# Two high-low splits as single GpSimd instructions, and the last maximum reduction one place later on VectorE

## The chip, the cores and the metric

One Trainium2 chip, of which the kernel uses one core. The metric is the device time of one execution in microseconds. Five engines run their own instruction streams in order and meet only through semaphores: TensorE (PE, its weight loads PEld), VectorE (DVE), ScalarE (ACT), GpSimd (POOL) and SyncE (SP, which here only issues DMA transfers).

## The reference

One Flamingo block over 32 batches of 100 query rows, width 256, fp32: gated cross-attention with 16 heads of 16 over 1444 context rows, and after it a gated mixture of 12 experts of which each row takes 3.

```python
x = x + tanh(g_xattn[0]) * xattn(layernorm(x), ctx_2048, ...)
x = x + tanh(g_ffn[0]) * ffn(layernorm(x), ...)
# xattn: Q, K, V = linear(query), linear(ctx), linear(ctx); 16 heads of 16
#   scores = einsum('bhsd,bhtd->bhst', Q, K) / 4
#   softmax(scores) @ V, then the output matrix Wo
# ffn: softmax over 12 logits, top 3; per expert relu(x w1 + b1) w2 + b2, weighted;
#   times (1 - 0.8 * phi_mask), where phi comes of a small MLP on the pooled output
```

## The kernel before

The kernel has two phases, `attention` and `experts`. The change is in `attention` alone, which ends near 1680 us.

**Steps.** The attention phase is one software pipeline, written out by hand. Every engine runs a loop `for g in range(FIRST, LAST)` over steps. One step handles one tile of 128 context rows for V, and at the same time other stages of other batches; a batch has 12 tiles, so a new batch starts every 12 steps. `batch_at(g, offset)` gives the batch whose stage with that offset is due at step g, and `tile_at` the same with a tile. A batch's own steps are counted from its first V tile (step 0). Its maxima products come at steps 6 to 17, the final reduction of the maxima at 17 or 18, its exponentials at 20 to 31, its P·V products at 21 to 32, and its output, routing and scatter at 33 to 45. The stages of a batch that is two ahead or two behind fall in the same steps: step 40 of one batch (line 667 on VectorE, the softmax of the router, and lines 699 and 700) is step 16 of the batch two later, and step 43 (line 712) is its step 19.

**Context.** 512 columns of the context (420 in the last of the three chunks of a batch) come in by one transfer into `ctx_raw`, as two halves of 128 rows of the width. TensorE multiplies in the fp32r format, so GpSimd splits the chunk into `ctx_hi` (add of zero, rounded to fp32r) and `ctx_lo` (`ctx_raw` minus `ctx_hi`); this is `split`, at steps -4, 0 and 4 (modulo 12: 8, 0 and 4), lines 389 and 394. It waits for the transfer and until the V products of the chunk two before it are done, which frees the buffer; the first split of a batch so starts when the V products at step 19 of the batch two ahead end. K and V come out of three products each (hi·hi, hi·lo, lo·hi).

**Maxima.** Four times per step TensorE computes 100x512 scores without maximum into one of two banks `max_ps` (line 809), and VectorE reduces each to one column (line 569). `maxes(g, 0)` to `maxes(g, 3)` on VectorE have small operations of the other stages between them: what stands behind `maxes(g, 1)` (line 667), behind `maxes(g, 2)` (lines 699, 700, 712) and behind `maxes(g, 3)` (line 733: the low half of K; line 753: the statistics of the layernorm; line 764: the one-hot of the routing). The product n + 2 waits for the reduction n. From the 48 columns VectorE makes `neg_max` (line 726), TensorE transposes it ahead of its second score product of step 18 (line 890, job "nm"), ScalarE copies it (line 482), and SyncE writes it as a row of `q_stack`, which the scores of step 20 use.

**TensorE's order** in one step: scores 0, maxima 0, half of V, job "nm" when due, scores 1, maxima 1, K (at odd steps), P·V of two tiles (at even steps), scores 2, maxima 2, the other half of V, scores 3, maxima 3, other small jobs.

Of the kernel before, what the change touches and what calls it, by code (L numbers as in the profile page):

```python
# [21 lines left out]
F32 = mybir.dt.float32  # L22
# [3 lines left out]
ALU = mybir.AluOpType  # L26
ACT = mybir.ActivationFunctionType
AX = mybir.AxisListType
# [4 lines left out]
KD = D // 128  # L33
# [4 lines left out]
CW = [sum(TW[TPC * j:TPC * j + TPC]) for j in range(NC)]  # L38
NP = NH // 2
UH = 4  # L40
MAXES = NC * NH
# [12 lines left out]
AT_XQ, AT_MAX, AT_NEG, AT_SCORE, AT_PV, AT_POST = -5, 6, 18, 20, 21, 33  # L54
# [7 lines left out]
def batch_at(g, offset):  # L62

    return (g - offset) // NT if (g - offset) % NT == 0 and 0 <= g - offset < NT * B else None
# [14 lines left out]
SMALL_NO = {job: n for n, job in enumerate(job for g in range(FIRST, LAST) for job in small_jobs(g))}  # L79


def wait(eng, sem, value):

    if not isinstance(value, int) or value > 0:
        eng.wait_ge(sem, value)
# [15 lines left out]
def attention(nc, x, ctxT, g_xattn, wqT, bq, wkT, bk, wvT, bv, woT, bo, wr, br,  # L101
              xs, x1s, qd, counts):
    with ExitStack() as ctx:
# [32 lines left out]
        zero = sb("zero_col", [128, 1])  # L136

        ctx_raw = sb("ctx_raw", [128, KD, 128 * TPC])
        ctx_hi = sb("ctx_hi", [128, 2, KD, 128 * TPC], F32R)
        ctx_lo = sb("ctx_lo", [128, 2, KD, 128 * TPC], F32R)  # L140
# [17 lines left out]
        max_part = [sb(f"max_part{p}", [SQ, NH, NC]) for p in range(2)]  # L158
        neg_max = sb("neg_max", [SQ, NH])
# [51 lines left out]
        ctx_hi_ready = sem("ctx_hi_ready")  # L211
        ctx_split = sem("ctx_split")
# [6 lines left out]
        small_done = sem("small_done")  # L219
# [10 lines left out]
        max_read = sem("max_read")  # L230
        neg_max_ready = sem("neg_max_ready")
# [118 lines left out]
        @block.gpsimd  # L350
        def _(pool):
            pool.memset(zero[:], 0.0).then_inc(const_ready, 1)
            pool.memset(ident[:], 0.0).then_inc(pool_setup, 1)
            pool.wait_ge(pool_setup, 1)
            pool.affine_select(out=ident[:], in_=ident[:], compare_op=ALU.not_equal, fill=1.0, base=0,
                               pattern=[[-1, 128]], channel_multiplier=1).then_inc(const_ready, 1)
            pool.memset(half[:], -0.5).then_inc(const_ready, 1)
            pool.memset(eps[:], EPS).then_inc(const_ready, 1)
            pool.wait_ge(const_ready, 4)

            def constants():
                pool.memset(tri[:], 1.0).then_inc(pool_setup, 1)
                pool.memset(lower[:], 1.0).then_inc(pool_setup, 1)
                pool.memset(ones[:], 1.0).then_inc(const_ready, 1)
                pool.wait_ge(pool_setup, 3)

                pool.affine_select(out=tri[:], in_=tri[:], compare_op=ALU.is_gt, fill=0.0, base=0,
                                   pattern=[[1, SQ]], channel_multiplier=-1).then_inc(const_ready, 1)

                pool.affine_select(out=lower[:], in_=lower[:], compare_op=ALU.is_gt, fill=0.0, base=0,  # L370
                                   pattern=[[1, NE], [-1, NE]], channel_multiplier=0).then_inc(const_ready, 1)
                for e in range(NE):
                    pool.memset(base[:, e:e + 1], float(e * REGION)).then_inc(const_ready, 1)
                for k in range(TOPK):
                    pool.memset(kth[:, k, :], float(k)).then_inc(const_ready, 1)
                pool.iota(slots_i[:], pattern=[[0, TOPK], [0, NE]], base=1,
                          channel_multiplier=1).then_inc(const_ready, 1)
                pool.memset(counts[:], 0.0).then_inc(counted, 1)
                pool.wait_ge(counted, 1)

            def split(c):
                b, j = divmod(c, NC)

                wait(pool, ctx_in, 16 * (c + 1))

                wait(pool, v_done, TPC * (c - 1))
                parts = [(k, slice(s, s + CW[j] // 2)) for k in range(KD) for s in (0, CW[j] // 2)]
                for k, cols in parts:
                    ins = pool.tensor_tensor(ctx_hi[:, c % 2, k, cols], ctx_raw[:, k, cols],  # L389
                                             zero[:].broadcast_to([128, CW[j] // 2]), ALU.add)  # L390
                ins.then_inc(ctx_hi_ready, 1)
                wait(pool, ctx_hi_ready, c + 1)
                for k, cols in parts:
                    ins = pool.tensor_tensor(ctx_lo[:, c % 2, k, cols], ctx_raw[:, k, cols],  # L394
                                             ctx_hi[:, c % 2, k, cols].bitcast(F32), ALU.subtract)
                ins.then_inc(ctx_split, 1)

            n_own = [0]

            def inv_std(mv, rstd, ready):  # L400
                pool.tensor_tensor(rstd[:, 1:2], mv[:, 1:2], eps[:], ALU.add).then_inc(pool_own, 1)
                n_own[0] += 1
                pool.wait_ge(pool_own, n_own[0])
                pool.tensor_tensor(rstd[:, 0:1], rstd[:, 1:2], half[:], ALU.pow).then_inc(ready, 1)

            for g in range(FIRST, LAST):
                for j in range(NC):
                    b = batch_at(g, 4 * j - 4)
                    if b is not None:
                        split(NC * b + j)  # L410
                if g == FIRST + 1:
                    constants()
                b = batch_at(g, AT_XQ - 2)
                if b is not None:
                    wait(pool, mv1_ready, b + 1)
                    inv_std(mv1, rstd1, rstd1_ready)
                b = batch_at(g, AT_POST - 6)
                if b is not None:

                    wait(pool, res_loaded, 16 * (b + 1))  # L420
                    wait(pool, const_row_ready, 1)
                    pool.tensor_tensor(x_res[:], x_res[:], const_row[:], ALU.add).then_inc(xconst_ready, 1)
                b = batch_at(g, AT_POST + 3)
                if b is not None:
                    wait(pool, mv2_ready, b + 1)
                    inv_std(mv2, rstd2, rstd2_ready)
                b = batch_at(g, AT_POST + 12)
                if b is not None:

                    wait(pool, row_ready, b + 1)  # L430
                    pool.tensor_tensor(counts[:], counts[:], chosen[:], ALU.add).then_inc(counted, 1)
                    for k in range(TOPK):
                        pool.indirect_dma_start(
                            out=xs, out_offset=bass.IndirectOffsetOnAxis(ap=row_of[:, k:k + 1], axis=0),
                            in_=x_row[:], in_offset=None).then_inc(scattered, 16)
            pool.wait_ge(counted, B + 1)
            pool.wait_ge(scattered, 16 * TOPK * B)
# [91 lines left out]
        def _(dve):  # L529
# [33 lines left out]
            def maxes(g, c):  # L563
                b, s = tile_at(g, AT_MAX)
                if b is None:
                    return
                m, j, h = MAXES * b + UH * s + c, s // TPC, UH * (s % TPC) + c
                wait(dve, max_done, m + 1)
                dve.tensor_reduce(max_part[b % 2][:, h, j:j + 1], max_ps[m % 2][0:SQ, 0:CW[j]], AX.X,  # L569
                                  ALU.max).then_inc(max_read, 1)  # L570
# [11 lines left out]
            p_self = pr[:].unsqueeze(2).broadcast_to([SQ, NE, NE])  # L582

            for g in range(FIRST, LAST):
                maxes(g, 0)
                b = batch_at(g, AT_POST + 1)
                if b is not None:
# [8 lines left out]
                b = batch_at(g, AT_POST + 3)  # L596
# [7 lines left out]
                b = batch_at(g, AT_POST + 6)  # L604
# [3 lines left out]
                b = batch_at(g, AT_POST + 7)  # L608
# [3 lines left out]
                b = batch_at(g, AT_POST + 8)  # L612
# [3 lines left out]
                b = batch_at(g, AT_POST + 9)  # L616
# [8 lines left out]
                b = batch_at(g, AT_POST + 10)  # L625
# [5 lines left out]
                b = batch_at(g, AT_POST + 11)  # L631
# [7 lines left out]
                b = batch_at(g, AT_XQ + 2)  # L639
# [7 lines left out]
                b = batch_at(g, AT_POST + 3)  # L647
# [69 lines left out]
                    then_chain(dve.tensor_reduce(route[:], picked[:], AX.X, ALU.add))  # L717

                maxes(g, 3)
                b = batch_at(g + 1, AT_NEG)  # L720
                if b is not None:

                    wait(dve, max_read, MAXES * (b + 1))
                    if b > 0:
                        dve.wait_ge(small_done, SMALL_NO["nm", b - 1] + 1)
                    dve.tensor_reduce(neg_max[:], max_part[b % 2][:], AX.X, ALU.max,
                                      negate=True).then_inc(neg_max_ready, 1)
                for j in range(NC):
                    for o in range(KD):
                        b = batch_at(g, 4 * j + 2 * o - 1)  # L730
# [721 lines left out]
```

## Time and profile before

| | |
|---|---|
| median of 3 runs | 2282.05 us (2281.90 to 2284.89) |
| the profiled execution, its time | 2282.05 us |
| its span | 2280.3 us |
| TensorE busy | 2146.6 us, 94% |
| VectorE busy | 1414.3 us, 62% |
| ScalarE busy | 1162.3 us, 51% |
| GpSimd busy | 803.2 us, 35% |
| DMA, mean share of 16 engines | 345.06 MB moved, mean 151 GB/s |

Times in the profile are microseconds from the start of the span, durations of single instructions in groups are nanoseconds. A line number stands for the place in the kernel that issued the instruction. An engine is idle before an instruction when it waits; the profile names what ended that idle time. Instructions of one engine overlap a little at their ends.

### The profile page before, as it was taken

The page shows a single profiled execution, that of the slowest core. Times are in us where ns is not written, and L with a number is a line of the kernel's source. Part 1 is how long each engine was busy: PE and PEld are TensorE (multiplying, and loading weights), DVE is VectorE, ACT ScalarE, POOL GpSimd, SP SyncE. Part 2 cuts the span into 40 slices and gives each one's busy share as a digit, 9 for nine tenths or more (in the row PEclk, how much of TensorE's full clock was granted, in tenths as well). Part 3 has the DMA queues.
Part 4 walks back from the last instruction along what each step waited for, and adds up shares of the span by engine and source line. Part 5 has one row for each costly group of instructions (what it writes and reads, how often), then busy time and mean ns, then how long its engine had stood idle before and what let it go on. Part 6 is the DMA issues. An engine that isn't in the chain of part 4 may idle for free. (4 is left out here: it accounts for less than half of the span.)

```text
span 2280.3 us, 61866 instructions
## 1 busy us (share of the span) xinstructions
PE 2146.6 (94%) x23534; PEld 1870.1 (82%) x23534; DVE 1414.3 (62%) x3219; ACT 1162.3 (51%) x2765; POOL 803.2 (35%) x1200
## 2 busy tenths in 40 slices
PE   5899999999999999999999999999993799999994
PEld 4688888888888888888888888888872678888883
DVE  4777777777777777777777777777743111111114
ACT  1366666666666666666666666666651223333330
POOL 4323433433433433443343343344211133333331
PEclk9999999999999999999999999999986899999996
DMA  5555555555555555555555555555403686777775
GB/s 137 146 132 151 138 139 138 134 148 137 132 137 139 146 139 141 134 139 144 136 131 139 150 134 144 134 135 137 125 19 104 209 270 187 218 220 218 210 222 158
DMA packets 253683, 345.06 MB, mean 151 GB/s; under 512 B 90280, under 2 KB 170508, under 8 KB 253260
## 3 DMA queue, kind: packets, MB, share of 16 engines
q1 hardware_dynamic: 222716, 304.93, 50.2%
q0 software_dynamic: 20256, 23.21, 5.2%
q10 hardware_dynamic: 10416, 12.98, 1.7%
q8 instruction: 186, 3.05, 0.6%
q14 instruction: 109, 0.89, 0.1%
HBM read 155.83 MB, written 42.86 MB: 87 GB/s over the span
## 5 line engine op out<-in xcount | busy, mean ns | idle before, releaser
L569 DVE TENSOR_REDUCE max_part<-max_ps 100x1 f32<-100x512 f32 (+1 forms) x1536 | 994.7, 655 | 349.2 <-PE max_ps L809 325.2
L452 ACT ACTIVATE probs<-score_ps 128x400 f32<-128x400 f32 (+1 forms) x1536 | 753.6, 503 | 427.6 <-PE score_ps L792 419.5
L792 PE MATMUL score_ps<-q_stack,k_stack 97*128 97x200 f32 (+1 forms) x3072 | 618.4, 284 | 4.6 <-ACT probs L452 3.4
L809 PE MATMUL max_ps<-k_stack,q_stack 96*100 96x512 f32 (+1 forms) x1536 | 597.2, 389 | 10.1 <-DVE max_part L569 9.6
L792 PEld LDWEIGHTS score_ps<-q_stack,k_stack 97*128 97x128 f32 (+1 forms) x3072 | 476.0, 184 | 78.0 <-issue 32.8
L389 POOL TENSOR_TENSOR ctx_hi<-ctx_raw,zero_col 128x256 fp32r<-128x256 f32 (+1 forms) x384 | 213.3, 586 | 467.7 <-PE v_ps L823 427.4
L859 PE MATMUL pv_ps<-probs,v_ones 128*17 128x100 f32 x12288 | 307.5, 253 | 0.6 <-ACT probs L452 0.6
L859 PEld LDWEIGHTS pv_ps<-probs,v_ones 128*17 128x17 f32 x12288 | 261.9, 99 | 45.1 <-issue 37.5
L809 PEld LDWEIGHTS max_ps<-k_stack,q_stack 96*100 96x100 f32 x1536 | 257.2, 167 | 21.6 <-DVE max_part L569 16.3
L1222 ACT ACTIVATE hid<-h_ps,b_c 128x256 f32<-128x256 f32 x245 | 116.0, 474 | 311.3 <-PE h_ps L1378 311.3
L1122 POOL DMA_INDIRECT results_by_token<-y_t,slot x98 | 152.9, 1561 | 343.1 <-DVE y_t L1329 185.3
L394 POOL TENSOR_TENSOR ctx_lo<-ctx_raw,ctx_hi 128x256 fp32r<-128x256 f32 (+1 forms) x384 | 257.2, 700 | 7.5
L1329 DVE SCALAR_TENSOR_TENSOR y_t<-y_ps,wexp,b_w 128x256 f32<-128x256 f32 x98 | 47.4, 484 | 318.3 <-PE y_ps L1392 318.3
L501 ACT ACTIVATE k_hl<-k_ps,bk_c 128x512 fp32r<-128x512 f32 (+1 forms) x192 | 127.1, 662 | 218.9 <-PE k_ps L840 201.3
L1378 PE MATMUL h_ps<-xT,w_raw 128*128 128x256 f32 x980 | 226.2, 387 | 10.1 <-DMA w_raw<-in_w 9.1
L823 PE MATMUL v_ps<-w_hi,ctx_hi 128*128 128x256 f32 (+1 forms) x768 | 218.4, 284 | 11.8 <-ACT v_ones L511 11.8
L1378 PEld LDWEIGHTS h_ps<-xT,w_raw 128*128 128x128 f32 x980 | 188.6, 194 | 41.5 <-DMA w_raw<-in_w 14.5
L1392 PE MATMUL y_ps<-w_raw,hid 128*128 128x256 f32 x980 | 219.5, 379 | 0.0
L823 PE MATMUL v_ps<-w_lo,ctx_hi 128*128 128x256 f32 (+1 forms) x768 | 216.0, 281 | 0.0
L823 PE MATMUL v_ps<-w_hi,ctx_lo 128*128 128x256 f32 (+1 forms) x768 | 215.8, 281 | 0.0
L1392 PEld LDWEIGHTS y_ps<-w_raw,hid 128*128 128x128 f32 x980 | 182.5, 190 | 22.9
L823 PEld LDWEIGHTS v_ps<-w_lo,ctx_hi 128*128 128x128 f32 (+1 forms) x768 | 142.3, 185 | 28.2
(186 smaller groups left out, 2289.5 us busy)
## 6 DMA issues: line engine op xcount, KB each, us to landing
k_stack<-k_hl SPq DMA_DIRECT2D x512, 128.0 KB, 2.6
w_raw<-in_w SPq DMA_DIRECT2D x98, 640.0 KB, 5.2
ctx_raw<-in_ctxT SPq DMA_DIRECT2D x64, 512.0 KB, 4.5
k_stack<-k_hl SPq DMA_DIRECT2D x512, 64.0 KB, 2.2
k_stack<-k_hl SPq DMA_DIRECT2D x256, 105.0 KB, 2.5
ctx_raw<-in_ctxT SPq DMA_DIRECT2D x32, 420.0 KB, 4.8
k_stack<-k_hl SPq DMA_DIRECT2D x256, 52.5 KB, 2.0
x_t<-rows_by_expert SPq DMA_DIRECT2D x49, 269.0 KB, 4.8
```

Source lines behind the costliest of these rows:

```text
L389: ins = pool.tensor_tensor(ctx_hi[:, c % 2, k, cols], ctx_raw[:, k, cols], zero[:].broadcast_to([128, CW[j] // 2]), ALU.add)
L394: ins = pool.tensor_tensor(ctx_lo[:, c % 2, k, cols], ctx_raw[:, k, cols], ctx_hi[:, c % 2, k, cols].bitcast(F32), ALU.subtract)
L452: act.activation(probs[0:tw, n % PROBS, :], score_ps[n % 2][0:tw, 0:UH * SQ], ACT.Exp, scale=SCALE).then_inc(exp_done, 1)
L501: act.activation(k_hl[:, o, 1, 0:CW[j]], k_ps[:, 0:CW[j]], ACT.Identity, bias=bk_c[:, o:o + 1]).then_inc(k_hi_ready, 1)
L569: dve.tensor_reduce(max_part[b % 2][:, h, j:j + 1], max_ps[m % 2][0:SQ, 0:CW[j]], AX.X, ALU.max).then_inc(max_read, 1)
L792: ins = pe.matmul(score_ps[n % 2][0:TW[i], 2 * SQ * p:2 * SQ * (p + 1)], k_stack[b % 2][:, 2 * u + p, 128 * i:128 * i + TW[i]], q_stack[b ...
L809: pe.matmul(max_ps[m % 2][0:SQ, 0:CW[j]], q_stack[b % 3][0:96, h // 2, SQ * (h % 2):SQ * (h % 2) + SQ], k_stack[b % 2][0:96, h // 2, k0[j] ...
L823: ins = pe.matmul(v_ps[0:tw, 0:D], c[:, (NC * b + i // TPC) % 2, k, keys], w[:, 1, k, :], start=(k == 0 and p == 0), stop=(k == KD - 1 and ...
L859: ins = pe.matmul(pv_ps[32 * h:32 * h + VW, u * SQ:u * SQ + SQ], v_ones[b % 2][:, i, UH * u + h, :], probs[:, n % PROBS, h * SQ:h * SQ + S ...
L1122: pool.indirect_dma_start(out=ys, out_offset=bass.IndirectOffsetOnAxis(ap=slot[(t - 1) % AHEAD][:, r:r + 1], axis=0), in_=y_t[(t - 1) % OU ...
L1378: ins = pe.matmul(h_ps[c][:, 0:RT], w1_raw[par][:, k, 128 * c:128 * c + 128], xT[:, k, :], start=(k == 0), stop=(k == KD - 1))
L1392: ins = pe.matmul(y_ps[r][:, 0:D], hid[other][:, m, rows], w2_raw[other][:, m, :], start=(m == 0), stop=(m == FM - 1))
```

## The change

In `split`, the eight GpSimd instructions of a chunk (four per half: two row halves by two column halves) become two, one for each of `ctx_hi` and `ctx_lo`, over both row halves and all columns; the semaphores count as before. On VectorE the reduction to `neg_max` moves from the place behind `maxes(g, 3)` of step 17, ahead of line 733, to the head of step 18, ahead of `maxes(g, 0)`; so lines 733, 753 and 764 of step 17 now come before it. Its waits are the same.

```diff
-                parts = [(k, slice(s, s + CW[j] // 2)) for k in range(KD) for s in (0, CW[j] // 2)]
-                for k, cols in parts:
-                    ins = pool.tensor_tensor(ctx_hi[:, c % 2, k, cols], ctx_raw[:, k, cols],
-                                             zero[:].broadcast_to([128, CW[j] // 2]), ALU.add)
-                ins.then_inc(ctx_hi_ready, 1)
+                a = (slice(None), c % 2, slice(None), slice(0, CW[j]))
+                pool.tensor_tensor(ctx_hi[a], ctx_raw[:, :, 0:CW[j]],
+                                   zero[:].unsqueeze(2).broadcast_to([128, KD, CW[j]]),
+                                   ALU.add).then_inc(ctx_hi_ready, 1)
                 wait(pool, ctx_hi_ready, c + 1)
-                for k, cols in parts:
-                    ins = pool.tensor_tensor(ctx_lo[:, c % 2, k, cols], ctx_raw[:, k, cols],
-                                             ctx_hi[:, c % 2, k, cols].bitcast(F32), ALU.subtract)
-                ins.then_inc(ctx_split, 1)
+                pool.tensor_tensor(ctx_lo[a], ctx_raw[:, :, 0:CW[j]], ctx_hi[a].bitcast(F32),
+                                   ALU.subtract).then_inc(ctx_split, 1)
...
             for g in range(FIRST, LAST):
+                b = batch_at(g, AT_NEG)
+                if b is not None:
+
+                    wait(dve, max_read, MAXES * (b + 1))
+                    if b > 0:
+                        dve.wait_ge(small_done, SMALL_NO["nm", b - 1] + 1)
+                    dve.tensor_reduce(neg_max[:], max_part[b % 2][:], AX.X, ALU.max,
+                                      negate=True).then_inc(neg_max_ready, 1)
                 maxes(g, 0)
...
                 maxes(g, 3)
-                b = batch_at(g + 1, AT_NEG)
-                if b is not None:
-
-                    wait(dve, max_read, MAXES * (b + 1))
-                    if b > 0:
-                        dve.wait_ge(small_done, SMALL_NO["nm", b - 1] + 1)
-                    dve.tensor_reduce(neg_max[:], max_part[b % 2][:], AX.X, ALU.max,
-                                      negate=True).then_inc(neg_max_ready, 1)
```

## Rows read from the trace of the kernel before

**Rows 1.** One stretch of the attention phase: busy time of each engine, TensorE's clock, DMA.

```profile
1000.00:1400.00 400.00, 398.27 (x5145) 349.87 (x5147) 313.89 (x709) 245.99 (x599) 157.80 (x259) 1.00 0.55 139
```

**Rows 2.** Who waited for whom: us in total, times, longest (SPq: SyncE's queue).

```profile
POOL ctx_hi L389 <- PE v_ps L823: 427.4, 76, 12.4
PEld max_ps L809 <- DVE max_part L569: 16.3, 30, 1.1
PE max_ps L809 <- DVE max_part L569: 9.6, 23, 0.8
SPq L286 <- ACT neg_max_rows L482: 82.5, 31, 18.8
```

**Rows 3.** Order of time, steps 17 to 18: start, duration, instruction.

```profile
1060.97 0.59 DVE L569 TENSOR_REDUCE max_part<-max_ps 100x1 f32<-100x420 f32 x1
...
1061.60 0.20 DVE L726 TENSOR_REDUCE neg_max<-max_part 100x16 f32<-100x48 f32 x1
1061.72 0.28 PE L823 MATMUL v_ps<-w_hi,ctx_lo 128*128 128x256 f32 x1
1061.72 0.74 DVE L733 SCALAR_TENSOR_TENSOR k_hl<-k_ps,bk_c,k_hl 128x512 fp32r<-128x512 f32 x1
1061.95 0.25 PE L890 MATMUL small_ps<-ident,neg_max 100*16 100x100 f32 x1
...
1062.38 0.17 DVE L753 BATCH_NORM_AGGREGATE mv<-stats 100x2 f32<-100x6 f32 x1
...
1062.55 0.68 DVE L569 TENSOR_REDUCE max_part<-max_ps 100x1 f32<-100x512 f32 x1
```

**Rows 4.** GpSimd's groups by shape: count, busy us, mean ns, idle before, releasers.

```profile
L394 POOL TENSOR_TENSOR ctx_lo<-ctx_raw,ctx_hi 128x256 fp32r<-128x256 f32 x256 | 179.4, 731 | 5.0
L389 POOL TENSOR_TENSOR ctx_hi<-ctx_raw,zero_col 128x256 fp32r<-128x256 f32 x256 | 148.7, 612 | 431.2 <-PE v_ps L823 414.9 <-DMA ctx_raw<-in_ctxT 16.3
...
L394 POOL TENSOR_TENSOR ctx_lo<-ctx_raw,ctx_hi 128x210 fp32r<-128x210 f32 x128 | 77.8, 638 | 2.5
L389 POOL TENSOR_TENSOR ctx_hi<-ctx_raw,zero_col 128x210 fp32r<-128x210 f32 x128 | 64.5, 536 | 36.5 <-DMA ctx_raw<-in_ctxT 24.0 <-PE v_ps L823 12.4
```

**Rows 5.** Order of time, steps 19 to 20, where a batch's first split runs.

```profile
1069.15 2.33 POOL L389 TENSOR_TENSOR ctx_hi<-ctx_raw,zero_col 128x256 fp32r<-128x256 f32 x4 [5.70 <-PE v_ps L823]
...
1069.30 0.52 DVE L712 TENSOR_TENSOR picked<-onehot,ew 100x36 f32<-100x36 f32 x1
...
1069.74 0.68 DVE L569 TENSOR_REDUCE max_part<-max_ps 100x1 f32<-100x512 f32 x1
...
1070.28 0.37 PE L792 MATMUL score_ps<-q_stack,k_stack 97*128 97x200 f32 x2
...
1070.49 0.45 PE L809 MATMUL max_ps<-k_stack,q_stack 96*100 96x512 f32 x1
...
1072.20 0.18 DVE L687 TENSOR_TENSOR picked<-onehot,place 100x36 f32<-100x36 f32 x1
...
1072.88 0.50 ACT L452 ACTIVATE probs<-score_ps 128x400 f32<-128x400 f32 x1 [1.69 <-PE score_ps L792]
```

**Rows 6.** One of VectorE's lines: count, duration in ns min/median/max, first and last start.

```profile
L712 DVE TENSOR_TENSOR picked<-onehot,ew x32: 184/520/527, 192.0 to 1738.2; 100x36 f32<-100x36 f32 x32
```

**Rows 7.** Order of time, step 16, where a batch's third split runs.

```profile
1052.49 2.02 POOL L389 TENSOR_TENSOR ctx_hi<-ctx_raw,zero_col 128x210 fp32r<-128x210 f32 x4
...
1054.59 2.41 POOL L394 TENSOR_TENSOR ctx_lo<-ctx_raw,ctx_hi 128x210 fp32r<-128x210 f32 x4
1054.94 0.31 DVE L667 TENSOR_SCALAR pr<-pexp,small 100x12 f32<-100x12 f32 x1
...
1056.24 0.60 DVE L569 TENSOR_REDUCE max_part<-max_ps 100x1 f32<-100x420 f32 x1 [0.99 <-PE max_ps L809]
```

**Rows 8.** The start, one VectorE instruction beside the first split.

```profile
13.56 0.76 DVE L758 TENSOR_SCALAR x_in<-x_in,mv,rstd 100x256 f32<-100x256 f32 x1 [1.04 <-POOL rstd L404]
18.91 0.77 PE L840 MATMUL k_ps<-ctx_hi,w_hi 128*128 128x512 f32 x1 [1.49 <-POOL ctx_lo L394]
```

## The prediction

> **What bounds the kernel now.** I read the stretches first. In the attention phase (until about 1680 us) TensorE is busy for 398.3 of 400 us at a granted clock of 1.00 [rows 1], so whatever makes TensorE wait there is paid, unless the same time comes back out of a later wait. Then I read who waits for whom [rows 2]: TensorE waits for VectorE's maxima (line 569) 53 times, 25.9 us in all, the two rows together; that is the only thing VectorE costs today. SyncE waits 82.5 us in all for the row of negated maxima, so its queue is ahead at that place. Last I read the order of time at the three places where the edits land: the change of step 17 to 18 of each batch [rows 3], where the reduction is moved, and the places where GpSimd's splitting of the context overlaps VectorE's small operations [rows 5 to 7]. The steps are counted from the batch's first V tile, twelve to a batch.
>
> **Part 1: the final maximum goes behind three instructions.** Before, the last line 569 of step 17 ends at 1061.56, line 726 starts at 1061.60, and the transpose that consumes it (PE L890) starts at 1061.95, 0.35 us after it; TensorE's instruction ahead of it began at 1061.72 and lets a follower in some 0.12 us later, near 1061.84 [rows 3]. So the transpose already comes when its input does and has no slack. After the change VectorE first does what stands at the end of step 17: the low half of K (line 733), then the statistics (line 753) and, from the third batch, the routing one-hot (line 764). Without a semaphore wait, an instruction here starts 0.08 us before its predecessor ends (733 runs 1061.72 to 1062.46, 753 starts at 1062.38). Line 733 would start at 1061.56 - 0.08 = 1061.48; from 733's start to the next line 569 is 1062.55 - 1061.72 = 0.83 us; so line 726 starts at 1062.31, 0.71 us later than before. Its own wait (all 48 maxima read) is long met. The transpose waits for it, TensorE runs in order, so everything behind it slips by 0.71.
>
> Is that covered? ScalarE's copy of the row waits for the transpose, with the exponentials behind it, and SyncE's transfer of the row and eight K transfers wait for the copy; all of them now wait for TensorE at this place (SyncE 82.5 us over 31 times, 2.7 us each [rows 2]) and slip with it. The row is needed two steps later. So the price is TensorE's: 0.71 x 28 batches, about 0.62 for three batches that lack one of the three instructions (the first two, and batch 30), nothing for the last: 19.9 + 1.9 = 21.8 us. From below: 0.62 for all 31, 19 us; from above, 0.83 and no overlap, 26 us. A gain is excluded here: nothing that TensorE waits for comes earlier except the low half of K by 0.24 us, which it does not need for two steps.
>
> **Part 2: eight GpSimd instructions become two.** Rows of two widths give their price [rows 4]. The high half takes 612 ns at 256 columns and 536 at 210: (612 - 536) / 46 = 1.65 ns per column and 0.19 us fixed. The low half, 731 and 638: 2.02 ns and 0.21 us. At 1024 columns that is 1.88 us and 2.28 us (at 840 columns 1.58 and 1.91). Four pieces take 2.33 us today [rows 5], so GpSimd gains nearly half a microsecond per half. GpSimd itself is off the path (it waits for TensorE's V tiles, 427.4 us [rows 2]), so by itself this is worth nothing.
>
> What it costs is on VectorE. Line 712, a product of 100x36 with both inputs in SBUF, takes 520 ns in the median and 184 at best [rows 6]. In the timeline it starts at 1069.30, just behind the first high piece (from 1069.15, 0.61 long, to 1069.76), and ends at 1069.82, 0.06 after that piece [rows 4, 5]. So VectorE was held until one GpSimd instruction was over, and no longer, although three more pieces followed. Line 687, of the same kind, begins late in a low piece and takes 0.18 [rows 5]. The Trainium skill, "SBUF — State Buffer", section "Who interferes with whom", says the same and speaks against this change: a VectorE instruction with two SBUF inputs and a GpSimd instruction that reads SBUF exclude each other for the whole instruction, and the one that issues second fully blocks. By that rule, the trace agrees.
>
> A high half in one instruction then holds line 712 from 1069.30 to 1069.15 + 1.88 + 0.06 = 1071.09 instead of 1069.82: 1.27 us more. Behind it VectorE has the last maximum of step 19 (line 569 at 1069.74, now 1071.01), and TensorE's second maximum product of step 20 (PE L809 at 1070.49) needs the bank that this one frees: there are two banks. That product follows its scores by 0.21 us (1070.28), which is what TensorE needs anyway, so it has no slack: it moves to 1071.76 [rows 5]. The P·V products stand behind it. This happens wherever a split starts at the end of step 19: the code has it for 28 of the 32 batches, and the median of line 712 says that it is the rule. 1.27 x 28 = 35.6 us. Bounds: slope alone, 1.69 us and a delay of 1.08, is 30 us; four mean pieces end to end, 2.45 us and 1.84, is 51 us. I take the line through the two widths.
> The Trainium skill, "GPSIMD Engine Reference", section "Performance versus the Vector engine", has a measured add of two inputs at 4497 ns for 2048 columns. By that, as an estimate, 1024 columns are 2.25 us, the delay 1.64 and this term 46 us.
>
> Line 687 (1072.20, then 1073.47) falls behind the low half's new end, 1071.11 + 2.28 = 1073.39: free [rows 5]. At step 16 [rows 7] the high half would run 1052.49 to 1054.07, the low one 1054.15 to 1056.06, and line 667 (start 1054.94) is held until 1056.09 instead of 1055.25. Its cover is VectorE's idle time until the next maximum at 1056.24: it just fits, with 0.15 us left. With four mean pieces end to end (2.14 and 2.55) the low half would end at 1057.26, 1.05 us too late, and 28 batches would pay 29 us. I take nothing. A small gain is possible in the few batches where today's pieces hold lines 699 and 700. In the start, line 758 takes 0.76 us, beside the first high piece, and would be held about 1.3 us longer; but K's first product waits there 1.49 us for the low half, which comes 0.9 us sooner [rows 8]. I take zero, within 1 us.
>
> **Sum.** 21.8 + 35.6 = 57.4 us. The profiled execution took 2282.05 us (its span 2280.3), which is also the median of the three. 2282.05 + 57.4 = 2339.5, so 2339 us, 2.5% slower. The forecast's own range takes each term's bounds short of the end-to-end one: 19 + 30 = 49 (2331) to 26 + 47 (both halves at the low half's rate, 28 x 1.67) = 73 (2355).
>
> **Rivals.**
> (a) The port does not cost: the long instruction's first read comes after line 712 has the port, as 0.15 us is not much of a lead, or a long GpSimd instruction lets VectorE in between. For it: the lead is small and a three-dimensional pattern may take longer to set up. Against it: the lead is the start of the same instruction kind, released by the same semaphore. Then only part 1 is left: 2304 us.
> (b) The long instructions cost more than the line through two widths says, four mean pieces end to end: 21.8 + 51 + 29 = 102 us, 2384 us. Against it: the pieces share a fixed part that is paid once now.
> (c) The other side, not slower: GpSimd is done about 0.9 us sooner per chunk and in fewer port grabs, VectorE gets ahead of the maxima, and the 53 waits of TensorE for maxima (25.9 us, at steps 17 and 20) vanish: 2282.05 + 21.8 - 25.9 = 2278 us. It decides once over 22 of these 25.9 us are gone. Against it: it needs the port to be free for lines 667, 699 and 712, and the first instruction in the way of 712 gets longer.
> (d) Part 1 is made up for: ScalarE and VectorE catch up in TensorE's wait and later waits shrink. Against it: ScalarE already waits for TensorE behind each P·V block, 1.69 us at step 20 [rows 5], so what it makes up is lost there. With part 2 it would give 2318 us.
>
> **How the numbers follow.** A measurement of this kernel tells about 0.2% (4.6 us) from no change. Forecast 0.68, (a) 0.13, (b) 0.06, (c) 0.06, (d) 0.07. The range must reach over (d) to (a) to leave out no more than 2 in 10: from 2301 to 2360 us it holds the forecast, (a) and (d), some 0.86, less tails. Faster: half of (c), 0.03; same: the other half and what (a) and (d) together might hide, 0.04; slower 0.93.
>
> **What would show it.** Line 726 starts behind 733, 753 and 764, and PE L890 is released by it with a wait of about 0.7 us, 31 times. GpSimd has 96 high and 96 low instructions of 1.6 to 1.9 and 1.9 to 2.3 us. Line 712's median is near 1.8 us and TensorE's waits for line 569 grow from 26 to about 60 us. Line 667's median is near 1.1 us with no wait of TensorE behind it. Line 687 stays near 0.18. The experts' phase does not change. I am wrong if line 712 stays at 0.2 or 0.5 us, if the merged instructions lie off the line, if line 667 reaches the maximum behind it, or if TensorE's granted clock falls in the attention phase.

## The result and the profile after

The changed kernel takes 2335.13 us in the median of 4 runs (2329.17 to 2342.71), the kernel before 2283.32 us (2281.90 to 2284.89). The ratio is 1.0226, with a 95% interval of 1.0207 to 1.0245: 2.3% slower, where 2339 us and 2.5% were forecast. The profiled execution took longer than any of these, 2347.81 us with a span of 2346.1 us; single durations and waits are taken from it, not the total.

The first views are one stretch of the attention phase, which answers to [rows 1], and who waited for whom, which answers to [rows 2].

```profile
1000.00:1400.00 400.00, 386.96 (x4999) 338.97 (x4999) 316.94 (x680) 236.00 (x575) 134.57 (x113) 1.00 0.53 133
```

```profile
POOL ctx_hi L388 <- PE v_ps L820: 471.7, 75, 13.2
...
PEld max_ps L806 <- DVE max_part L566: 51.4, 59, 1.3
...
PE max_ps L806 <- DVE max_part L566: 38.8, 47, 1.1
...
ACT neg_max_rows L479 <- PE small_ps L887: 31.7, 32, 1.7
...
PE small_ps L887 <- DVE neg_max L588: 21.0, 32, 1.1
```

TensorE was busy for 398.3 of 400 us and is now for 387.0, at the same granted clock of 1.00. Two waits of its matrix products (rows that begin with PE) have come up: 21.0 us for `neg_max` (line 588; 1.1 us, once, before) and 38.8 us instead of 9.6 for the maxima. The edit has moved the line numbers by a few. The rows of PEld are the same waits seen from the weight loads, so the two kinds must not be added.

Order of time where step 17 turns into step 18, which answers to [rows 3]:

```profile
1101.90 0.59 DVE L566 TENSOR_REDUCE max_part<-max_ps 100x1 f32<-100x420 f32 x1
...
1102.41 0.74 DVE L730 SCALAR_TENSOR_TENSOR k_hl<-k_ps,bk_c,k_hl 128x512 fp32r<-128x512 f32 x1
...
1102.66 0.28 PE L820 MATMUL v_ps<-w_hi,ctx_lo 128*128 128x256 f32 x1
1103.07 0.17 DVE L750 BATCH_NORM_AGGREGATE mv<-stats 100x2 f32<-100x6 f32 x1
1103.16 0.16 DVE L761 TENSOR_TENSOR onehot<-rank,kth 100x36 f32<-100x36 f32 x1
1103.24 0.19 DVE L588 TENSOR_REDUCE neg_max<-max_part 100x16 f32<-100x48 f32 x1
...
1103.58 0.25 PE L887 MATMUL small_ps<-ident,neg_max 100*16 100x100 f32 x1 [0.65 <-DVE neg_max L588]
```

From the end of the last maximum (1101.90 + 0.59 = 1102.49) to the transpose it was 1061.95 - 1061.56 = 0.39 us [rows 3]; now it is 1103.58 - 1102.49 = 1.09 us: 0.70 us more, as forecast (0.71). Steps 19 to 20 answer to [rows 5], and two groups of GpSimd to [rows 4]:

```profile
1110.76 1.89 POOL L388 TENSOR_TENSOR ctx_hi<-ctx_raw,zero_col 128x1024 fp32r<-128x1024 f32 x1 [6.62 <-PE v_ps L820]
1110.90 1.80 DVE L717 TENSOR_TENSOR picked<-onehot,ew 100x36 f32<-100x36 f32 x1
...
1112.63 0.68 DVE L566 TENSOR_REDUCE max_part<-max_ps 100x1 f32<-100x512 f32 x1
1112.73 2.36 POOL L392 TENSOR_TENSOR ctx_lo<-ctx_raw,ctx_hi 128x1024 fp32r<-128x1024 f32 x1
...
1113.36 0.48 PE L806 MATMUL max_ps<-k_stack,q_stack 96*100 96x512 f32 x1 [1.11 <-DVE max_part L566]
```

```profile
L392 POOL TENSOR_TENSOR ctx_lo<-ctx_raw,ctx_hi 128x1024 fp32r<-128x1024 f32 x64 | 151.7, 2370 | 5.0
L388 POOL TENSOR_TENSOR ctx_hi<-ctx_raw,zero_col 128x1024 fp32r<-128x1024 f32 x64 | 121.1, 1892 | 469.4 <-PE v_ps L820 459.4 <-DMA ctx_raw<-in_ctxT 10.0
```

The product of line 717 (712 before) is on VectorE from 1110.90 to 1112.70, 0.05 us beyond the end of the one high instruction at 1112.65. The maximum behind it starts at 1112.63, and TensorE waits 1.11 us for the bank that this maximum frees. One batch of the 28 shows the opposite order; the first column tells it:

```profile
1217.82 0.18 DVE L717 TENSOR_TENSOR picked<-onehot,ew 100x36 f32<-100x36 f32 x1
1217.98 1.89 POOL L388 TENSOR_TENSOR ctx_hi<-ctx_raw,zero_col 128x1024 fp32r<-128x1024 f32 x1 [6.94 <-PE v_ps L820]
```

Here VectorE began 0.16 us ahead of the GpSimd instruction and was over 0.02 us after its start; the product took 0.18 us instead of 1.80. A product that is through before the split starts is not held. Three lines of VectorE over all batches, as count and min/median/max in ns (line 717 answers to [rows 6]):

```profile
L692 DVE TENSOR_TENSOR picked<-onehot,place x32: 176/180/1940, 197.0 to 1804.5; 100x36 f32<-100x36 f32 x32
```

```profile
L717 DVE TENSOR_TENSOR picked<-onehot,ew x32: 185/1800/1806, 192.8 to 1804.0; 100x36 f32<-100x36 f32 x32
```

```profile
L672 DVE TENSOR_SCALAR pr<-pexp,small x32: 223/1147/1975, 177.8 to 1800.3; 100x12 f32<-100x12 f32 x32
```

At step 16, which answers to [rows 7], line 672 (667 before) is held until the low half is over, and the maximum behind it comes just after:

```profile
1148.59 1.98 POOL L392 TENSOR_TENSOR ctx_lo<-ctx_raw,ctx_hi 128x840 fp32r<-128x840 f32 x1
...
1149.44 1.15 DVE L672 TENSOR_SCALAR pr<-pexp,small 100x12 f32<-100x12 f32 x1
...
1150.73 0.59 DVE L566 TENSOR_REDUCE max_part<-max_ps 100x1 f32<-100x420 f32 x1
```

It ends at 1150.59, 0.02 after the GpSimd instruction, and 0.14 ahead of the maximum: the cover holds, by as little as forecast (0.15). The start, which answers to [rows 8]:

```profile
13.56 1.98 DVE L755 TENSOR_SCALAR x_in<-x_in,mv,rstd 100x256 f32<-100x256 f32 x1 [1.04 <-POOL rstd L401]
...
18.35 0.77 PE L837 MATMUL k_ps<-ctx_hi,w_hi 128*128 128x512 f32 x1
```

Line 755 (758 before) is held for 1.98 us instead of 0.76, and K's first product still comes earlier, at 18.35 instead of 18.91.

### The profile page after: what moved, and what is told of

Read it like the earlier page. It is cut to its first block and busy times, and to the rows that moved or that the text cites. A ratio compares the mean times of both kernels' runs of the same rounds, so it can differ in the third digit from the quotient of the medians.

```text
span 2346.1 us, 61290 instructions
## 1 busy us (share of the span) xinstructions
PE 2157.1 (92%) x23534; PEld 1871.2 (80%) x23534; DVE 1470.4 (63%) x3219; ACT 1160.8 (49%) x2765; POOL 719.7 (31%) x624
## 5 line engine op out<-in xcount | busy, mean ns | idle before, releaser
L806 PE MATMUL max_ps<-k_stack,q_stack 96*100 96x512 f32 (+1 forms) x1536 | 598.3, 390 | 39.7 <-DVE max_part L566 38.8
L388 POOL TENSOR_TENSOR ctx_hi<-ctx_raw,zero_col 128x1024 fp32r<-128x1024 f32 (+1 forms) x96 | 171.8, 1790 | 507.8 <-PE v_ps L820 471.7
L392 POOL TENSOR_TENSOR ctx_lo<-ctx_raw,ctx_hi 128x1024 fp32r<-128x1024 f32 (+1 forms) x96 | 215.0, 2240 | 7.5
```

Of the source, the lines that this page charges most:

```text
L388: pool.tensor_tensor(ctx_hi[a], ctx_raw[:, :, 0:CW[j]], zero[:].unsqueeze(2).broadcast_to([128, KD, CW[j]]), ALU.add).then_inc(ctx_hi_read ...
L392: pool.tensor_tensor(ctx_lo[a], ctx_raw[:, :, 0:CW[j]], ctx_hi[a].bitcast(F32), ALU.subtract).then_inc(ctx_split, 1)
L806: pe.matmul(max_ps[m % 2][0:SQ, 0:CW[j]], q_stack[b % 3][0:96, h // 2, SQ * (h % 2):SQ * (h % 2) + SQ], k_stack[b % 2][0:96, h // 2, k0[j] ...
```

## The experiments

All comparisons are with the kernel before on the same chip. The two theories: that VectorE pays for the length of one GpSimd instruction at one place and TensorE for the place of the reduction at another, and that these add up; against it, that only one of the two parts costs, that later waits give something back, or that long GpSimd instructions cost more widely.

**Each part alone.** `pool_part` has the GpSimd edit only, `negmax_part` the moved reduction only.

> The GpSimd edit alone, the reduction to neg_max where it was. The theory (a VectorE instruction that needs the port is held for the whole GpSimd instruction): about 36 us over before, 2319 us, plus some us for batches in which the third split comes late; line 712 at 1.80 us in the median; no wait for the transpose of neg_max. The rival that the whole loss comes of the moved reduction: no change, 2283 us. The rival that the two parts feed each other: less than 30 us here and less than 18 in the other part.

> The moved reduction alone, eight GpSimd instructions per chunk. The theory: TensorE waits about 0.65 to 0.71 us for it in 31 batches, 20 to 22 us over before, 2304 us, line 712 at 0.52 us. The rival that the wait is made up for by later waits that shrink: under 10 us.

| kernel | median us | ratio | 95% interval |
|---|---|---|---|
| GpSimd part alone | 2316.72 | 1.0150 | 1.0127 to 1.0174 |
| reduction alone | 2304.71 | 1.0094 | 1.0070 to 1.0118 |
| both (the change) | 2335.13 | 1.0226 | 1.0207 to 1.0245 |

The parts are 1.5% and 0.94%, together 2.44%, at the upper end of the interval of the change: about 34 and 21 us of 2283, where 35.6 and 21.8 were forecast. The distance from one reduction to `neg_max` to the next, as the median of 26 batches, tells the same without the noise of whole executions: 51.53 us before, 52.77 with the GpSimd part alone and 52.24 with the reduction alone, so 1.24 and 0.71 us a batch. With both it is 53.57, and 53.47 without ten batches that have a wait of another kind (told behind the experiments); their sum is 51.53 + 1.24 + 0.71 = 53.48. The parts don't feed each other. In the profile of the reduction alone the transpose waits alone, with the same 0.65 us:

```profile
1072.10 0.74 DVE L733 SCALAR_TENSOR_TENSOR k_hl<-k_ps,bk_c,k_hl 128x512 fp32r<-128x512 f32 x1
1072.92 0.20 DVE L591 TENSOR_REDUCE neg_max<-max_part 100x16 f32<-100x48 f32 x1
...
1073.27 0.25 PE L890 MATMUL small_ps<-ident,neg_max 100*16 100x100 f32 x1 [0.65 <-DVE neg_max L591]
```

**The held product out of the way.** In the changed kernel line 712's product is issued one maximum earlier, so that it is over before the split starts.

```diff
                     after_chain()
                     then_chain(dve.tensor_scalar(ew[:], ew[:], small[:, 5:6], None, ALU.mult))
+                    after_chain()
+                    then_chain(dve.tensor_tensor(picked[:], onehot[:], ew[:].unsqueeze(2).broadcast_to(
+                        [SQ, TOPK, NE]), ALU.mult))
...
                 b = batch_at(g, AT_POST + 10)
                 if b is not None:
-                    after_chain()
-                    then_chain(dve.tensor_tensor(picked[:], onehot[:], ew[:].unsqueeze(2).broadcast_to(
-                        [SQ, TOPK, NE]), ALU.mult))
```

> The changed kernel, with the VectorE product of line 712 one place earlier, ahead of the third maximum of its step, so that it is over before the split starts. The theory: its 1.8 us become about 0.2, TensorE's wait of 1.1 us for the maxima at step 20 goes, and about 28 x 1.27 = 35 us come back: about 2300 us. The rival that long GpSimd instructions cost otherwise (later splits, any VectorE instruction slower): under 10 us come back.

2300.49 us (ratio 1.0082, 1.0058 to 1.0105): 35 us less than the changed kernel, with the same two long GpSimd instructions per chunk, and no slower than the reduction alone (1.0094, 1.0070 to 1.0118). The profile, the product in all batches and then in one, ahead of the split:

```profile
L689 DVE TENSOR_TENSOR picked<-onehot,ew x32: 195/197/198, 190.8 to 1751.5; 100x36 f32<-100x36 f32 x32
```

```profile
1129.86 0.20 DVE L689 TENSOR_TENSOR picked<-onehot,ew 100x36 f32<-100x36 f32 x1
1130.20 1.47 DVE L566 TENSOR_REDUCE max_part<-max_ps 100x1 f32<-100x512 f32 x2
...
1130.67 1.90 POOL L388 TENSOR_TENSOR ctx_hi<-ctx_raw,zero_col 128x1024 fp32r<-128x1024 f32 x1 [6.62 <-PE v_ps L818]
```

So the whole loss of the GpSimd part, within the noise, was one small VectorE product per batch. Line 687's product now meets the low half (1.63 us at 1133.45 in this profile) without a wait of TensorE behind it: it fills a place where VectorE had waited 0.73 us for TensorE in the kernel before, behind the P·V products of step 20.

**Which half, and the length of one instruction.** `hi_whole` has only the high half in one instruction, `lo_whole` only the low half, and `two_each` has two instructions of 512 columns per half; in all three the reduction is in its old place. The edit of `two_each`:

```diff
-                parts = [(k, slice(s, s + CW[j] // 2)) for k in range(KD) for s in (0, CW[j] // 2)]
+                parts = [(k, slice(s, s + CW[j])) for k in range(KD) for s in (0,)]
...
-                                             zero[:].broadcast_to([128, CW[j] // 2]), ALU.add)
+                                             zero[:].broadcast_to([128, CW[j]]), ALU.add)
```

> Only the high half in one instruction, the low half in four pieces, the reduction to neg_max where it was. The port theory: the whole loss of the GpSimd edit, 32 to 35 us over before, about 2317 us, since line 712 is held by the high half; line 667 then meets the low pieces. The rival that the loss is spread over both halves: about half of it.

> Only the low half in one instruction. The port theory: line 712 stays at 0.52 us; line 667 is held until the low half's end, some 0.2 us beyond its cover at step 16, and line 687 up to 1.6 us, which the idle time behind it covers nearly: 0 to 8 us over before, 2284 to 2292 us. The rival that the loss is spread over both halves: 16 us.

> Each half in two instructions of 512 columns (420 in the last chunk) instead of four. The port theory prices by the length of one instruction: 0.19 + 512 x 1.65 ns = 1.03 us instead of 0.61, line 712 at 0.95 us, TensorE's wait at step 20 longer by 0.42 us in 28 batches, at most 12 us over before, less what slack there is (0.15 us a batch would make it 8). The rival that it is the number of instructions or the pattern of three dimensions that costs: no change, as no instruction has more than one row half.

| kernel | one high instruction, us | line 712, median us | median us | ratio | 95% interval |
|---|---|---|---|---|---|
| four pieces (before) | 0.612 | 0.520 | 2283.76 | | |
| two pieces | 1.038 | 0.950 | 2292.46 | 1.0034 | 1.0023 to 1.0044 |
| high half whole | 1.893 | 1.800 | 2313.35 | 1.0134 | 1.0113 to 1.0155 |
| low half whole | 0.612 | 0.520 | 2285.53 | 1.0008 | 0.9999 to 1.0017 |

The rows of `two_each`, the instruction and the product that it holds:

```profile
L389 POOL TENSOR_TENSOR ctx_hi<-ctx_raw,zero_col 128x512 fp32r<-128x512 f32 x128 | 130.3, 1038 | 430.3 <-PE v_ps L823 421.0 <-DMA ctx_raw<-in_ctxT 9.3
```

```profile
L712 DVE TENSOR_TENSOR picked<-onehot,ew x32: 185/950/954, 193.5 to 1750.3; 100x36 f32<-100x36 f32 x32
```

Line 712 ends with the high instruction it meets: in all three lengths it is 0.09 us shorter, as it starts 0.14 us later and ends 0.05 us later. The time follows line 712: 0.43 us more of it makes 28 x 0.43 = 12 us, measured 8; 1.28 us more makes 36, measured 31 (from the ratios). A few us less than the product says, in both; from one reduction to the next it is 0.39 and 1.24 us more (medians), 0.04 short of line 712's growth. It is not the pattern of three dimensions, which the two pieces do not have, and they cost. Nor is it the smaller number of instructions or that pattern by itself, as `lo_whole` has both and costs next to nothing: 0.08% (-0.01 to 0.17), though the distance from one reduction to the next grows by 0.15 us in the median (51.68). Two VectorE instructions are held by its low half, for 1.58 and 1.79 us in the median:

```profile
L666 DVE TENSOR_SCALAR pr<-pexp,small x32: 222/1581/1976, 177.0 to 1735.5; 100x12 f32<-100x12 f32 x32
```

```profile
L686 DVE TENSOR_TENSOR picked<-onehot,place x32: 190/1788/1798, 194.3 to 1739.7; 100x36 f32<-100x36 f32 x32
```

Both stand where VectorE had waited for TensorE in the kernel before (0.99 us behind line 667 [rows 7], 0.73 us behind line 687), while line 712 has a maximum behind it that TensorE needs at once.

**Cover for the transpose.** The reduction stays late (eight GpSimd instructions), but TensorE transposes its result behind the P·V products of step 18, and ScalarE copies it behind its second exponential.

```diff
+                exps(g, 1)
                 b = batch_at(g, AT_NEG)
...
-                exps(g, 1)
...
                 values(g, 0)
-                for kind, b in small_jobs(g):
-                    if kind == "nm":
-                        small_job(kind, b)
...
                 times_v(g)
+                for kind, b in small_jobs(g):
+                    if kind == "nm":
+                        small_job(kind, b)
                 scores(g, 2)
```

> The moved reduction alone, with its consumers moved too: TensorE transposes it behind the P-V products of step 18 and ScalarE copies it behind its second exponential. The theory (the price is TensorE's place in its order, not the reduction's): the 22 us are gone, 2280 to 2284 us, since the transpose has then 2 us of cover. The rival that VectorE's new order costs by itself or the later row delays the scores of step 20: 2300 us.

2272.97 us, ratio 0.9958 (0.9945 to 0.9971): the 21 us are gone, and 10 more, where 2280 to 2284 us had been expected. The profile shows the transpose without a wait for its input, 1.56 us after the reduction starts:

```profile
1059.96 0.19 DVE L591 TENSOR_REDUCE neg_max<-max_part 100x16 f32<-100x48 f32 x1
...
1060.02 1.57 PE L859 MATMUL pv_ps<-probs,v_ones 128*17 128x100 f32 x64
...
1061.52 0.25 PE L890 MATMUL small_ps<-ident,neg_max 100*16 100x100 f32 x1
```

To see where the 10 us come from, the same consumers' move was made with the reduction in its old place:

> The kernel before with only the consumers of neg_max moved (transpose behind the P-V products, copy behind the second exponential), the reduction where it was. If the moved reduction by itself is worth nothing once its consumers have cover: the same as the moved reduction with moved consumers, 2273 us, 0.4% faster than before. If the gain there came of VectorE's new order (low half of K sooner): 2280 us or more.

2274.66 us, ratio 0.9962 (0.9951 to 0.9974): the same gain. So it comes of the consumers, and the reduction's place is worth nothing once they have cover. From one reduction to `neg_max` to the next, the median over 26 batches is 51.53 us in the profile before and 51.37 with the reduction and its consumers late: 0.16 us each, 5 us of the 10. Some 0.10 of the 0.16 is the lag of the transpose in the kernel before: it starts 0.22 us behind the V product ahead of it (median), where a score product follows one at 0.12. Where the other 5 us lie, the profiles don't show.

**Both cures, with long and with short GpSimd instructions.**

> The changed kernel with both cures: line 712 ahead of the split, and the transpose and copy of neg_max behind the P-V products of step 18. If the two costs are all there is and add up: the changed kernel less 35 less 30 us, 2270 us, faster than before by 0.5%. If the merged instructions cost elsewhere: 2283 us or more.

> The kernel before (eight GpSimd instructions per chunk) with both cures, line 712 earlier and the consumers of neg_max later. If the merged GpSimd instructions are worth something once nothing is held by them: 2273 us, 4 us slower than the changed kernel with both cures (2269). If the gain of 4 us there came of the earlier line 712: 2269 us.

> Two GpSimd instructions per chunk and both cures, the reduction to neg_max where it was before the change. With its consumers covered, the reduction's place should not matter: 2269 us as with the changed place, within 3 us.

| kernel, with both cures | median us | ratio | 95% interval |
|---|---|---|---|
| the changed kernel | 2268.80 | 0.9934 | 0.9921 to 0.9948 |
| four pieces per half, reduction in its old place | 2272.84 | 0.9955 | 0.9939 to 0.9970 |
| whole halves, reduction in its old place | 2272.56 | 0.9946 | 0.9927 to 0.9965 |

The changed kernel with both cures has the lowest median of all, 66 us below the changed kernel as it was and 0.7% below the kernel before. Both costs are thereby accounted for. Whether the long instructions are by then worth anything, the times don't settle: the intervals of the three overlap, and the third came in 3.6 us above the expected 2269, not within 3. The medians from one reduction to the next, one profile each, say that little is left to win: 51.25 us for the first, 51.32 with four pieces, 51.26 with whole halves and the old place. So the place of the reduction is worth nothing there, and the long instructions some 0.06 us a batch, 2 us in all.

## Why the prediction was right, and what in it was not

The sum of 57.4 us was measured as 51.8 (47 to 56 by the interval): the two terms are right in kind, and a little too large together. By term:

- *The reduction goes 0.71 us later and TensorE has no slack.* Right: 0.70 us in the profile, and 0.71 from one reduction to the next with this part alone. The term of 21.8 us was measured as 0.94%, 21 us. "No slack" was even too mild: the kernel before already lost something there, which the late consumers gave back.
- *A GpSimd instruction's price by the line through two widths.* The high half was forecast at 1.88 us and is 1.892. The low one was forecast at 2.28 and is 2.37, 4% over; at 840 columns 1.91 and 1.98. It had no effect, as 0.14 us of cover was left (step 16).
- *Line 712 held for 1.27 us more, in 28 batches.* Right in kind: 1.80 us in the median, 1.28 more. The Trainium skill, "SBUF — State Buffer", section "Who interferes with whom", has it that whichever of the two issues first holds the port for the whole instruction and the other fully blocks. The trace agrees where GpSimd leads, by 0.14 us: 1.80 us. Where VectorE leads, by 0.16 us, its product is over when GpSimd starts, so that order is hardly tested. In that one batch nothing is lost, which is what rival (a) says, though for another reason (there VectorE is ahead; where GpSimd leads, even by 0.14 us, the hold is whole), and there are 27 and not 28. The mis-sized term is this one, slightly: 1.24 us a batch and not 1.27, and 27 batches; 35.6 us was forecast, the part alone measures 1.5%, 34 us, and the high half alone 31.
- *Line 667 just covered.* Right in regular batches. In the profile before, seven batches have a wait of TensorE for a maximum at step 17, of 0.3 to 0.8 us, 3.3 us in all; in the changed kernel's four have one, of 0.1 to 0.5 us, 1.1 us in all. So the late splits, third splits that come later than in most batches, did not grow dearer.
- *TensorE's waits for line 569 grow from 26 to about 60 us.* The base was wrong: the prediction had added the rows of weight loads and products [rows 2], which are the same time twice. The products' row alone goes from 9.6 to 38.8, by 29 us. For the same reason rival (c) had not 25.9 us to win but about 10, and could never have reached "not slower" with 21.8 us to pay. It deserved less than its 0.06. Nor were the maxima all that VectorE cost: TensorE also waited 14.4 us for line 758, once, at the start, and it still does (15.6).
- *Later waits give nothing back (rival d).* Right: the parts add up. Rival (b), long instructions dearer than the line, is out by the rows of GpSimd.
- *The experts' phase does not change.* Not shown by this profile: from the last `neg_max` to the end it takes 610.2 us, before 605.5. The code of that phase is the same; the source of the difference was not looked for. That profile also has ten waits of TensorE at step 22, five for ScalarE and five for a maximum, of 0.45 to 0.72 us, 6.0 us in all:

```profile
852.31 0.47 PE L789 MATMUL score_ps<-q_stack,k_stack 97*128 97x200 f32 x2 [0.64 <-ACT probs L449]
```

```profile
258.74 0.48 PE L806 MATMUL max_ps<-k_stack,q_stack 96*100 96x512 f32 x1 [0.45 <-DVE max_part L566]
```

No other profile of these kernels has them. Their batches are some 0.9 us longer than the rest. With the experts' phase that is about as much as the 12.7 us by which this execution lies over the median; what causes them is open.

## What to carry to other kernels

Merging GpSimd instructions saves their fixed part, here 0.9 us per chunk, on an engine that was waiting anyway. In return a VectorE instruction of the kinds that were held here, and that starts during one, waits until its end. Before merging, look for such VectorE instructions within the new length and for what stands behind each: one with idle time of VectorE behind it cost next to nothing at 1.8 us, one with a reduction behind it that TensorE needs cost nearly all of its 1.28 us. A consumer on the engine that is the bound should stand in its order where its input is long ready: moving the transpose and its copy later gave 9 us, and with it in place the reduction's own place made no difference.

## What the runs showed of the hardware

- The hold ends with the GpSimd instruction. The end of a held instruction (lines 712 and 667) lies 0.02 to 0.06 us behind it, at lengths of 0.61, 1.04, 1.89 and 1.98 us. Among four pieces back to back line 712 was held by the first alone (0.52 us). A product that starts 0.16 us ahead and takes 0.18 isn't slowed; how GpSimd fares when a VectorE instruction that came first runs on beside it, these rows don't show.
- It holds for a product of two SBUF inputs (lines 712 and 687) and for a `tensor_scalar` with one input tensor in SBUF too (line 667: 0.22 us alone, 1.15 behind a low half; line 758: 0.40 us alone, 0.76 behind a high piece, 1.98 behind a whole high half). The maxima of line 569, whose input is in PSUM, are not held: at 512 columns they take 0.69 us in the median alone and beside a GpSimd instruction of the split (347 such in the profile before, 257 in the changed kernel's).
- One GpSimd `tensor_tensor` of 128 partitions costs, as a line through three widths, 0.19 us and 1.66 ns per column with a broadcast column as second input (0.612, 1.038 and 1.893 us at 256, 512 and 1024), and 0.18 us and 2.14 ns with two full inputs (0.731, 1.279 and 2.370 us). The widths of 210 and 256 columns gave the second slope 6% too low.
